# Weighted expert rows added by scatter onto a DRAM copy of the residual, in place of a final combine on VectorE

### What is the reference?

```python
xt = _layernorm(x)                                   # N=2500, D=256
top_p, top_idx = jax.lax.top_k(softmax(xt @ Wr + br), 2)
weights = top_p / top_p.sum(axis=-1, keepdims=True)
xe = xn[None] * ln_g[:, None] + ln_b[:, None]        # xn: xt normalised again
h = gelu(einsum('end,edh->enh', xe, W1) + b1)        # H=1024
y = einsum('enh,ehd->end', h, W2) + b2
out = x + sum over the two chosen experts of weight * y
```

### What was edited?

The two weights of a node are laid out by slot (`w_slot`), in the placement step, by a second set of columns in the same product that finds the rows. ScalarE multiplies each block's result by its weight (`weigh`), in place, behind the Gelu of the block two further on. The scatter adds to `ysum`, a DRAM copy of the residual made before the loop, and each scatter waits for the one before it. Behind the last scatter, `ysum` is copied from DRAM to `out`; the final barrier, the loads of the results and the combine on VectorE are gone.

```diff
@@ sync
+            for q in range(NC):
+                sp.dma_start(ysum[q * 512:(q + 1) * 512, :].rearrange("(t p) d -> p t d", p=P), acc[:, 4 * q:4 * q + 4, :]).then_inc(S("sum_init"), 16)
+            sp.dma_start(ysum[NP:NP + P, :], acc[:, 0, :]).then_inc(S("sum_init"), 16)
...
-            barrier(sp)
-            for c in range(NC):
-                for q, y_ in enumerate((y1, y2)):
...
-                    sp.dma_start(y_[:, 4 * c:4 * c + full, :], yrows[r0:r0 + full * P, :].rearrange("(t p) d -> p t d", p=P)).then_inc(S(f"y_in{c}"), 16)
...
+            sp.wait_ge(S("y_sum"), 1)
+            for q in range(4):
+                r0, r1 = q * (N // 4), (q + 1) * (N // 4)
+                sp.dma_start(out[r0:r1, :].rearrange("(a b) d -> a (b d)", b=5), ysum[r0:r1, :].rearrange("(a b) d -> a (b d)", b=5)).then_inc(S("out"), 16)
+            sp.wait_ge(S("out"), 16 * 4)
@@ gpsimd
             def scatter(b):
-                pool.wait_ge(S("e_out"), b + 3)
-                pool.indirect_dma_start(out=yrows, out_offset=bass.IndirectOffsetOnAxis(ap=y_row[:, b:b + 1], axis=0),
-                                        in_=y_out[:, b % 2], in_offset=None).then_inc(S(f"e_y{b % 2}"), 16)
+                pool.wait_ge(S("e_out"), b + 1)
+                if b:
+                    pool.wait_ge(S(f"e_y{(b - 1) % 2}"), 16 * ((b - 1) // 2 + 1))
+                pool.indirect_dma_start(out=ysum, out_offset=bass.IndirectOffsetOnAxis(ap=y_row[:, b:b + 1], axis=0),
+                                        in_=y_out[:, b % 2], in_offset=None, compute_op=ALU.add).then_inc(S(f"e_y{b % 2}"), 16)
...
-            pool.nop()
-            barrier(pool)
+            pool.sem_inc(S("y_sum"), 1)
@@ vector, placement
+            v.wait_ge(S("wexp"), 1)
+            step(v.tensor_scalar(wgt[:, 0], wgt[:, 1], 1.0, None, ALU.add))
+            step(v.reciprocal(wgt[:, 0], wgt[:, 0]))
+            step(v.tensor_tensor(wgt[:, 1], wgt[:, 1], wgt[:, 0], ALU.mult))
...
                 step(v.tensor_tensor(hot_b, along(iota_blk, NB), spread(slot_blk, NB), ALU.is_equal))
                 v.tensor_tensor(hot_p, along(iota_pos, P), spread(place_f, P), ALU.is_equal)
+                step(v.tensor_tensor(hot_w, hot_b, spread(wgt, NB), ALU.mult))
                 v.tensor_tensor(hot_b, hot_b, spread(node, NB), ALU.mult).then_inc(S("place"), 1)
...
+            v.tensor_copy(w_slot, ps[:, 5, NB:2 * NB])
-            v.tensor_scalar(second, found, NP + 0.5, -float(NP), ALU.is_gt, ALU.mult)
-            step(v.tensor_tensor(second, second, found, ALU.add))
@@ vector, behind the loop
-            for t in range(NT):
...
-                step(v.scalar_tensor_tensor(acc[0:n, t], y1[0:n, t], wgt[0:n, 0, t:t + 1], acc[0:n, t], ALU.mult, ALU.add))
-                v.scalar_tensor_tensor(acc[0:n, t], y2[0:n, t], wgt[0:n, 1, t:t + 1], acc[0:n, t], ALU.mult, ALU.add).then_inc(S("final"), 1)
@@ scalar
+            def weigh(b, u):
+                a.wait_ge(S("e_mid"), b + 3)
+                a.activation(y_out[:, u], y_out[:, u], ACT.Identity, scale=w_slot[:, bass.ds(b, 1)]).then_inc(S("e_out"), 1)
+            gelu(0, 0)
+            gelu(1, 1)
+            with a.Fori(1, NPAIR) as bb:
                 gelu(2 * bb, 0)
+                weigh(2 * bb - 2, 0)
                 gelu(2 * bb + 1, 1)
+                weigh(2 * bb - 1, 1)
+            weigh(NB_MAIN - 2, 0)
+            weigh(NB_MAIN - 1, 1)
@@ tensor
-                    ins = pe.matmul(ps[:, 5, 0:NB], place_hot[c % 2][0:n, i], blk_hot[c % 2][0:n, i],
+                    ins = pe.matmul(ps[:, 5, 0:2 * NB], place_hot[c % 2][0:n, i], blk_hot[c % 2][0:n, i].rearrange("p w n -> p (w n)"),
```

More of the change, by code:

```diff
@@ L93, in build @@
         xrows = nc.dram_tensor("xrows", (NP, D), F32).ap()
-        yrows = nc.dram_tensor("yrows", (TOPK * NP + SLOTS, D), F32).ap()
+        ysum = nc.dram_tensor("ysum", (NP + P, D), F32).ap()
         off = 0
@@ L245, in build @@
         place_hot = [view(WR_B + 20480, [TQ, P], F32), small([TQ, P])]
-        blk_hot = [small([TQ, NB]), small([TQ, NB])]
+        blk_hot = [small([TQ, 2, NB]), view(RC_B, [TQ, 2, NB], F32)]
         slot_i, place_f, slot_blk = small([TOPK, NT], I32), small([TOPK, NT]), small([TOPK, NT])
-        found, second, unused = small([NB]), small([NB]), small([NB])
+        found, unused, w_slot = small([NB]), small([NB]), view(R_B, [NB], F32)
         assert rt[0] <= RC_B + 13824
@@ L274, in build @@
         assert WR_B + 23552 + 16384 <= C_B
-        y1, y2 = view(0, [NT, D], F32), view(NT * D * 4, [NT, D], F32)
         PHASES1 = 3
@@ L373, in _ @@
             barrier(sp)
-            barrier(sp)
-            for c in range(NC):
-                for q, y_ in enumerate((y1, y2)):
-                    rows = min(512, N - c * 512)
-                    full = rows // P
-                    r0 = q * NP + c * 512
-                    sp.dma_start(y_[:, 4 * c:4 * c + full, :], yrows[r0:r0 + full * P, :].rearrange("(t p) d -> p t d", p=P)).then_inc(S(f"y_in{c}"), 16)
[L383 to L391, removed]
+            sp.wait_ge(S("y_sum"), 1)
[3 more added lines that the diff above has]
+            sp.wait_ge(S("out"), 16 * 4)
         @block.gpsimd
@@ L459, in _ @@
             pool.iota(iota_blk, [[1, NB]], base=0, channel_multiplier=0, allow_small_or_imprecise_dtypes=True)
-            pool.iota(y_free, [[P, NB]], base=TOPK * NP + 1, channel_multiplier=1, allow_small_or_imprecise_dtypes=True)
-            pool.iota(node, [[NP, TOPK], [P, NT]], base=1, channel_multiplier=1, allow_small_or_imprecise_dtypes=True)
+            pool.iota(y_free, [[0, NB]], base=NP + 1, channel_multiplier=1, allow_small_or_imprecise_dtypes=True)
+            pool.iota(node, [[0, TOPK], [P, NT]], base=1, channel_multiplier=1, allow_small_or_imprecise_dtypes=True)
             pool.iota(valid, [[0, 1]], base=0, channel_multiplier=1, allow_small_or_imprecise_dtypes=True).then_inc(S("blk"), 1)
@@ L482, in _ @@
             gather(3)
+            pool.wait_ge(S("sum_init"), 16 * (NC + 1))
             for b in range(NB_MAIN):
@@ L857, in _ @@
             v.tensor_copy(slot_blk, slot)
-            step(v.tensor_copy(place_f, slot_i))
+            v.tensor_copy(place_f, slot_i)
+            v.wait_ge(S("wexp"), 1)
+            step(v.tensor_scalar(wgt[:, 0], wgt[:, 1], 1.0, None, ALU.add))
+            step(v.reciprocal(wgt[:, 0], wgt[:, 0]))
+            step(v.tensor_tensor(wgt[:, 1], wgt[:, 1], wgt[:, 0], ALU.mult))
             for c in range(NC):
                 hot_p = place_hot[c % 2].rearrange("p (q t) n -> p q t n", q=TOPK)
-                hot_b = blk_hot[c % 2].rearrange("p (q t) n -> p q t n", q=TOPK)
+                hot_b, hot_w = (blk_hot[c % 2][:, :, w].rearrange("p (q t) n -> p q t n", q=TOPK) for w in range(2))
                 def spread(col, n):
@@ L884, in _ @@
             v.wait_ge(S("found"), NC)
+            v.tensor_copy(w_slot, ps[:, 5, NB:2 * NB])
             step(v.tensor_copy(found, ps[:, 5, 0:NB]))
-            v.tensor_scalar(second, found, NP + 0.5, -float(NP), ALU.is_gt, ALU.mult)
+            v.tensor_scalar(x_row, found, -1.0, 0.0, ALU.add, ALU.max)
             step(v.tensor_scalar(unused, found, 0.5, None, ALU.is_lt))
             step(v.tensor_tensor(unused, unused, y_free, ALU.mult))
-            step(v.tensor_tensor(second, second, found, ALU.add))
-            v.scalar_tensor_tensor(y_row, found, -1.0, unused, ALU.add, ALU.add)
-            v.tensor_scalar(x_row, second, -1.0, 0.0, ALU.add, ALU.max).then_inc(S("rows_known"), 1)
+            v.scalar_tensor_tensor(y_row, found, -1.0, unused, ALU.add, ALU.add).then_inc(S("rows_known"), 1)
             v.wait_ge(S("blk_e"), 1)
[L893 to L896, removed]
             for i in range(IN_LAYER + EARLY + BESIDE, 2 * NE):
@@ L900, in _ @@
             v.sem_inc(S("e_lo"), 2)
-            v.sem_inc(S("e_out"), 2)
+            v.sem_inc(S("e_mid"), 2)
             barrier(v)
@@ L933, in result @@
                     v.wait_ge(S(f"e_y{u}"), 16 * bb)
-                v.scalar_tensor_tensor(y_out[:, u:u + 1], ps[:, 6 + u:7 + u, 0:D], 1.0 / WS, b2_all[:, bass.ds(e, 1), :], ALU.mult, ALU.add).then_inc(S("e_out"), 1)
+                v.scalar_tensor_tensor(y_out[:, u:u + 1], ps[:, 6 + u:7 + u, 0:D], 1.0 / WS, b2_all[:, bass.ds(e, 1), :], ALU.mult, ALU.add).then_inc(S("e_mid"), 1)
             v.wait_ge(S("b2_in"), 16)
@@ L965, in _ @@
             v.nop()
-            barrier(v)
-            for t in range(NT):
-                n = P if t < NT - 1 else LAST
-                if t % 4 == 0:
-                    v.wait_ge(S(f"y_in{t // 4}"), 16 * TOPK * (1 if t < NT - 4 else 2))
-                step(v.scalar_tensor_tensor(acc[0:n, t], y1[0:n, t], wgt[0:n, 0, t:t + 1], acc[0:n, t], ALU.mult, ALU.add))
-                v.scalar_tensor_tensor(acc[0:n, t], y2[0:n, t], wgt[0:n, 1, t:t + 1], acc[0:n, t], ALU.mult, ALU.add).then_inc(S("final"), 1)
         @block.scalar
@@ L1139, in gelu @@
```

(12 more changed lines are left out.)

### What does the profiler show before the change?

One profiled execution on the slowest core, in us unless ns is written; L12 is line 12 of the kernel. 1 busy time (PEld: TensorE's weight loads), 2 busy tenths in 40 slices (PEclk: granted clock), 3 DMA queues, 4 the chain that ended last, 5 costly groups with the idle time before them and its releaser, 6 DMA issues. The chain is left out here.

```text
span 1036.9 us, 19875 instructions
## 1 busy us (share of the span) xinstructions
PE 851.1 (82%) x6601; PEld 563.0 (54%) x6602; DVE 601.1 (58%) x1132; ACT 365.2 (35%) x818; POOL 207.3 (20%) x202
## 2 busy tenths in 40 slices
PE   0367677698899999999999999575599999999930
PEld 0234455354344444444444445465499999999930
DVE  8977886655572215121261138869567777777716
ACT  0434644723110102110031024573245555556520
POOL 5104333000000100010001011000234444444410
PEclk9868776999999999999999999655699999999975
DMA  9000000000000000000001235620211111111108
GB/s 292 6 1 1 1 1 1 1 1 2 1 1 0 0 1 1 1 0 0 1 0 41 81 121 180 226 89 13 67 39 43 51 40 51 46 46 46 40 28 291
DMA packets 35196, 47.92 MB, mean 46 GB/s; under 512 B 5690, under 2 KB 29748, under 8 KB 35028
## 3 DMA queue, kind: packets, MB, share of 16 engines
q1 hardware_dynamic: 27776, 34.82, 10.0%
q0 software_dynamic: 4544, 12.20, 3.7%
q10 hardware_dynamic: 2836, 0.38, 0.3%
HBM read 36.44 MB, written 10.95 MB: 46 GB/s over the span
## 5 line engine op out<-in xcount | busy, mean ns | idle before, releaser
L1154 PE MATMUL ps<-mem 128*128 128x128 f16 (+3 forms) x1376 | 332.2, 267 | 14.8 <-DVE mem L927 4.4
L1155 PE MATMUL ps<-mem 128*128 128x128 f16 (+3 forms) x1376 | 333.8, 267 | 0.0
L1156 PE MATMUL ps<-mem 128*128 128x128 f16 (+3 forms) x1376 | 333.1, 266 | 0.0
L1346 PE MATMUL ps<-mem 128*128 (+1 forms) x1200 | 255.4, 374 | 0.0
L1346 PEld LDWEIGHTS ps<-mem 128*128 128x128 f16 x1200 | 117.4, 98 | 135.6
L1154 PEld LDWEIGHTS ps<-mem 128*128 128x128 f16 (+1 forms) x1376 | 135.8, 99 | 59.4 <-issue 14.6
L1155 PEld LDWEIGHTS ps<-mem 128*128 128x128 f16 (+1 forms) x1376 | 135.8, 99 | 35.1 <-issue 2.7
L1156 PEld LDWEIGHTS ps<-mem 128*128 128x128 f16 (+1 forms) x1376 | 135.9, 99 | 34.2 <-issue 3.5
L745 DVE TENSOR_TENSOR mem<-ps,mem 128x512 f32 (+2 forms) x30 | 19.0, 674 | 205.5 <-PE ps L1346 205.5
L1134 ACT ACTIVATE mem<-ps,mem 128x128 f32<-128x128 f32 x352 | 95.8, 383 | 112.0 <-PE ps L1156 112.0
L455 POOL TENSOR_TENSOR mem<-mem 128x512 f32<-128x512 f32 (+1 forms) x30 | 38.0, 1285 | 333.7 <-ACT mem L1081 333.7
(11 more groups left out here) (244 smaller groups left out, 889.5 us busy)
## 6 DMA issues: line engine op xcount, KB each, us to landing
mem<-L_ffn_W SPq DMA_DIRECT2D x16, 1024.0 KB, 7.6
mem<-yrows SPq DMA_DIRECT2D x8, 512.0 KB, 7.6
xrows<-mem SPq DMA_DIRECT2D x5, 512.0 KB, 2.9
out<-mem SPq DMA_DIRECT2D x4, 512.0 KB
mem<-x SPq DMA_DIRECT2D x2, 768.0 KB, 5.7
mem<-L_gnn_W SPq DMA_DIRECT2D x3, 512.0 KB, 10.5
mem<-L_gnn_Wf SPq DMA_DIRECT2D x4, 256.0 KB, 10.4
mem<-L_ffn_b SPq DMA_DIRECT2D x1, 1024.0 KB, 4.5
```

Of the source, the lines that this page charges most:

```text
L1154: pe.matmul(out_, w_hi, x_hi, start=first, stop=False)
L1155: pe.matmul(out_, w_hi, x_lo, start=False, stop=False)
L1156: return pe.matmul(out_, w_lo, x_hi, start=False, stop=last)
L1346: ins = pe.matmul(ps[:, bass.ds(2 * (c % 2) + f, 1), 0:n], g_[:, s_, f * P:(f + 1) * P], at[:, bass.ds(c * NT + s_, 1), 0:n], start=s_ == ...
```

### How fast was the old version?

| what | before |
|---|---|
| median of 3 runs | 1038.68 us (1037.72 to 1038.85) |
| the profiled execution, its span | 1038.59 us, 1036.9 us |
| TensorE busy, from 830 to 900 us (in the loop) | 69.29 of 70 us, granted clock 1.00 |
| VectorE, ScalarE busy in the same stretch | 50.96 us, 39.73 us |
| gather of 128 rows, from issue to landing, median | 2.8 us |
| scatter of 128 rows, from issue to landing, median | 3.0 us |
| ScalarE, 128x256 f32 from PSUM (L1074) | 383 ns |
| last `result` on VectorE starts | 997.49 us |
| DMA from 1014 to 1032 us (loads of yrows, first stores) | 335 GB/s |

### What was expected?

The prediction took TensorE, busy 69.29 of 70 us in the loop, as the bound. From 1038.7 us it added 16 (loop) and 5 (placement) and took off 17 (tail): 1043 us, 8 times in 10 between 1027 and 1060.

### Did it help?

Slower: a run takes 3.0% more time than it did.

The changed kernel takes 1070.12 us (1067.31 to 1072.43) against 1038.53 us: 1.030 times the time before, 95% interval 1.028 to 1.033. Its profiled execution takes 1071.3 us with a span of 1069.4 us. The two spans differ by 32.5 us.

| stretch of the span | before | after | difference |
|---|---|---|---|
| start to first turn | 736.3 | 739.5 | +3.2 |
| first to last turn (the loop) | 244.7 | 290.4 | +45.7 |
| last turn to end | 55.9 | 39.5 | -16.4 |

The account below looks back on a forecast made before the run.

Parts of the forecast that it names:

- That TensorE would wait at the turn for the gather: In the loop: the scatter goes out 4.4 us later, so the gather behind it lands 0.8 us too late for its turn.
- 3.6 us of slack: In the loop before the change: gathered rows land at about 869.5, and the turn needing them starts at 873.08.
- the loop's term: In the loop: each block pays about half of the 0.8 us delay, about 0.4 us x 42 = 16 us lost.
- the forecast's path: In the loop: Gelu copy ends 868.26, weighting 0.4 us, 0.3 us to GpSimd, scatter at about 868.95, then gather and turn.
- a slower adding scatter makes it more: In the loop: a scatter slowed by its add would raise the cost per block; no separate size given.
- The halving: In the loop: the delayed chain from scatter to gather crosses two turns, so each block pays about half the delay.
- The placement step, about 5 us: Placement step: five more multiplies of 0.54 us, weight steps and twice the columns in a product cost about 5 us.
- The tail, 17 us gained: Behind the loop: drain, load and combine go; copy starts about 1003.5, end about 1020 in place of 1036.9.
- The rival, a copy on 5 of 16 DMA engines at 105 GB/s: Final copy: outer dimension 125 limits the engines; copy takes 24 us, kernel about 1052 us; chance 4 in 10.
- The way to the other side, about 1027 us with the gather keeping its slack: In the loop: the gather is not late, the loop stays as it is, kernel about 1027 us; chance of faster 0.28.

### Why the loop cost three times what was forecast

The main cause of the slowdown: GpSimd issues the gather of a later block behind the scatter of this one, and the change makes that scatter both later (it waits for a weighting on ScalarE that stands behind the Gelu two blocks further on) and longer, so the gathered rows reach TensorE late. With only these two issues swapped, so that the gather goes first, the loop fell from 290.4 us to 244.8 us (244.7 before the change) and the kernel from 1070.12 to 1024.96 us.

**That TensorE would wait at the turn for the gather, and so the direction: right.** The forecast put 3.6 us of slack against a scatter 4.4 us later. In the changed kernel 42 waits of the turn's loads and multiplies are for the gathered rows, where there were none (a turn's weight load and its multiply count one each).

**The size of the loop's term, "about 0.4 us x 42 = 16 us": the step that failed.** It measured 45.7 us. That the scatter would go out 4.4 us later was right: it started 0.42 us ahead of the next Gelu (864.57 against 864.99) and now starts 3.94 us behind that Gelu's start (888.30 against 884.36). From the start of the Gelu to the turn the forecast's path had about 8.9 us, taking the 1.79 us that the scatter's issue had before; the changed kernel needs 10.02 us (884.36 to 894.38), where TensorE's own work fills 8.09 us (864.99 to 873.08 before). The forecast said that "a slower adding scatter makes it more", but put nothing in the sum for it: half of the 0.8 us by which it had the rows late is already the whole 0.4 us. The issue went from 1.79 us to 2.95 us, and that is all of the missing time on the path. The path crosses two turns, so half of 1.93 us is paid by each block: 0.97, against 45.7 / 43 = 1.06 measured. The halving was sound; the issue time in it was not.

The forecast also had TensorE at one speed. Over the loop its busy time rose from 237.68 to 245.56 us for the same 3087 multiplies, and the granted clock, 1.00 from 760 to 980 us before, now falls at times: it was 0.50 (1.2 GHz) from 880 to 883 us, after TensorE had stood idle from 877.4 to 879.4 us. With the gather issued first no turn waited for a gather and the busy time was 237.83 us. That may be the 0.09 us a block that the path leaves open; no run separates it.

**What made the issue long.** Against the 1.79 us of before, 1.16 us were added. Three things lie in the 2.95 us. The add itself: with VectorE idle the last scatter took 1.55 us, and 0.97 us in the kernel before. The split of the Gelu's result on VectorE (the subtraction that gives its low part), whose last 0.6 us fell into this issue: about 0.5 us. At the end of the changed kernel, where the copies of W1 are over, a scatter with these 0.6 us of the split beside it took 2.01 us against 1.55 us; with the add left out it was 1.45 us against 0.97 us; and a scatter that met only the split's last 0.16 us took 1.62 us. The copy of W1 on VectorE, 1.23 us a block: with it cut to 16 columns this issue fell from 2.95 to 2.04 us (the median from 2.64 to 2.04) and the loop by 16 us, to 274.1. This copy was no news, though: a plain scatter beside it took 1.79 us before, 0.82 us above its 0.97. New are the add and the split. The parts are not the same everywhere. With the weighting left out, so that the scatter kept its old place, the adding scatter took 1.59 or 1.79 us in most blocks, with the whole copy of W1 beside it, where the plain one had taken 1.38 to 1.79 us.

The Trainium skill, "SBUF — State Buffer", on who interferes with whom, says that a VectorE copy in a two-port mode and GpSimd's writing of DMA descriptors shut each other out. The run with the shortened copy agrees in direction, with 0.6 us less per issue in the median; the 1.79 us of a scatter that had the whole 1.23 us inside it are only 0.24 us above its 1.55 us, so the issue was not held up for the whole copy there. The page's inference that an operation with two SBUF inputs should leave descriptor writing alone is not what the 0.5 us beside the split suggest.

The rows of before already held a part of this: the plain scatter's issue took 0.97 us at the end of the kernel and 1.38 and 1.79 us inside the loop, there each time with the copy of W1 running beside it.

```profile
870.13 1.38 POOL L472 DMA_INDIRECT yrows<-mem  x1 [2.49 <-DVE mem L934]
989.67 0.97 POOL L472 DMA_INDIRECT yrows<-mem  x1 [4.42 <-DVE mem L934]
```

Moving the scatter moved it onto two operations of VectorE in place of one, and the forecast carried the old number over.

**The placement step, about 5 us: 3.2 us.** The five multiplies of 0.54 us came. The product with twice the columns took 421 ns a multiply against 427 ns, so little came of the 2 us or so that the forecast's 5 us left for it and for the weight steps.

**The tail, 17 us gained: 16.4 us, by two misses that cancel.** The forecast had the copy to `out` start at 1003.5 us and take until 1020, 16.5 us. Placement step and loop moved everything behind them by 48.9 us, so 1003.5 became 1052.4; the copy was issued at 1058.46, 6 us later. The last scatters wait for each other, 4.4 to 5 us from one to the next. Against that the copy of 2.56 MB took 10.9 us from its first issue to the end of the span, 5.6 us less than forecast. That the sum of the tail came out is luck.

**The rival, a copy on 5 of 16 DMA engines at 105 GB/s: did not come.** The windows show up to 400 GB/s, with a busy share of 1.16 of all 16 engines, which excludes it here. The rule of divisors in the Trainium skill, "DMA: Bandwidth & Descriptors", on why a DMA increments its semaphore by 16, would give 5 if the instruction carried the outer dimension of 125 as it is written; whether it did, no run shows.

**The way to the other side, about 1027 us with the gather keeping its slack: not what the change does, but what it would do.** With the gather issued first it took 1024.96 us. With the weighting left out it took 1019.3 us with a loop of 244.9 us.

### What carries over to other kernels?

On an engine that issues DMAs in order, moving one issue moves all behind it: compare the slack of the next load, not of the store that was changed, and issue the load first if it depends on less. The time that GpSimd needs for an issue belongs to the place in the schedule: look at what VectorE runs beside it there, and take the duration from a row with the same neighbours. Here the adding scatter took 1.55 us with an idle VectorE and 2.95 us with a copy and a split (a subtraction of two SBUF tensors) in its way.

### What was not expected of the hardware?

An indirect scatter of 128 rows of 1 KB with an add held GpSimd for 1.55 us where the plain one took 0.97, both with VectorE idle, and landed 3.7 us after its issue at the quickest, the plain one 2.4 us. Where the last 0.6 us of a VectorE subtraction of two SBUF tensors (128x1024, f32 to f16) ran beside the issue, it was about 0.5 us longer, with the add (2.01 us) and without it (1.45 us); with 0.16 us of it beside the issue, 0.07 us longer. A busy TensorE and ScalarE did not lengthen it: the plain 0.97 us were measured beside both. The price moves with the overlap: with the add left out, the 1.23 us copy fell on the gather behind the scatter, whose issue went from 1.0 to 1.96 us. VectorE's copy lengthens too at times: it took 1.37 us where it began 0.9 us into a scatter's issue, but 1.23 us where it began 1.6 us into one. A copy from DRAM to DRAM in rows of 5 KB ran at 280 to 400 GB/s from 1060 to 1066 us, 340 in the mean, about the 335 GB/s that the loads and stores of the tail before had reached.
